# One projection matmul per image row, output bands added in memory, the maximum found by rows, and new call orders

### What does this kernel compute?

```python
def layer0(x):                       # drop a box around each channel's maximum
    T = one_hot_rows(top_k(sigmoid(w2 @ relu(w1 @ x.mean((2, 3)))), 38))
    max_idx = argmax(x.reshape(B * C, H * W), axis=1)
    mh, mw = max_idx // W, max_idx % W
    S = 1 - in_box(mh - 2, mh + 2, mw - 2, mw + 2)
    return where(T, x * S * (H * W / S.sum()), x)

def layer1(x):                       # layer 2 is alike, with other masks
    fs = fft2(einsum("mc,bchw->bmhw", w_in, x))       # 16 maps
    gain = gain_from_two_peaks(energy_by_angle(abs(fs)))
    return x + einsum("cm,bmhw->bchw", w_out, ifft2(fs * gain).real)

def layer3(x):
    x = x + bn(depthwise3x3(x)); x = x + ffn(x)
    x = x + windowed_attention(x)    # 7 x 7 windows, 4 heads
    x = x + bn(depthwise3x3(x)); return x + ffn(x)
```

### Which lines change?

The projection runs one matmul for each image row with all 48 columns (3 sets of 16 maps), even rows into partitions 0 to 55 and odd rows into 64 to 119, where it ran two of 24 columns. The row transform takes 28 rows of one parity (padded to 32) of two maps at a time. The second FFN's product is copied by ScalarE to one of two buffers and added to the stored output by a transfer with `accum_op`; the convolution's result is stored before. The maximum's place is found by a maximum over each row, the index of the row, a fetch of that row from memory by index, and the index in it. `expand` moved from the end of step i to the start of step i+1, and the calls in every `step_` are in a new order. Some buffers share memory now.

```diff
-PROW = 21
+PROW = 20
+HH = H // 2
...
-    tabs["cos"], tabs["sin"], tabs["nsin"] = pairs(cos), pairs(sin), pairs(-sin)
+    def by_parity(a):
+        rows = np.zeros((2, 2, 32, R2))
+        for t in range(2):
+            for m in range(2):
+                rows[t, m, :HH, m * H:(m + 1) * H] = a[t::2]
+        return rows.reshape(C, R2)
+
+    tabs["cos"], tabs["sin"], tabs["nsin"] = by_parity(cos), by_parity(sin), by_parity(-sin)
...
-        projw = sb("projw", [C, 2, 3, MP])
+        projw = sb("projw", [C, 3, NM])
...
-        proj_sb = sb("proj_sb", [SLOT + W, 3 * MP, H])
+        proj_sb = sb("proj_sb", [C, 3 * NM, 32])
         hid_b = sb("hid_b", [C, 2, 2, BPIX])
-        q_sb = hid_f[:, :, :].rearrange("p a b -> p (a b)")[0:R2, 0:2 * MP * KX].rearrange("p (a b c) -> p a b c", a=MP, b=2)
-        t_sb = sb("t_sb", [4 * KX, 2, 2, R2])[:, :, :, :]
+        ob_sb = sb("ob_sb", [C, 2, BPIX])
+        q_sb = hid_f[:, :, :].rearrange("p a b -> p (a b)")[:, 0:2 * MP * KX].rearrange("p (a b c) -> p a b c", a=MP, b=2)
+        t_sb = hid_f[:, :, :].rearrange("p a b -> p (a b)")[0:4 * KX, 0:4 * R2].rearrange("p (a b c) -> p a b c", a=2, b=2)
...
+        row_max, top_row = zjunk[:, 0:H], zjunk[:, SLOT:SLOT + W]
...
             def store(i, c):
-                pool.wait_ge(out_ready, i * NB + 2 * c + 2)
+                pool.wait_ge(x6_ready, i * NCH + c + 1)
                 pool.dma_start(y_d[i, :, c * CROW * W:(c + 1) * CROW * W],
-                               x6[:, c * CROW * W:(c + 1) * CROW * W]).then_inc(out_done, 16)
+                               x6[:, c * CROW * W:(c + 1) * CROW * W]).then_inc(x6_stored[c], 16)
+
+            def add_to_output(i, r):
+                pool.wait_ge(x6_stored[r // 2], (i + 1) * 16)
+                pool.wait_ge(out_ready, i * NB + r + 1)
+                pool.dma_start(y_d[i, :, r * BPIX:(r + 1) * BPIX], ob_sb[:, r % 2, :], accum_op=ALU.add).then_inc(out_done[r % 2], 16)
+
+            def gather_row(i):
+                pool.wait_ge(row_known, i + 1)
+                pool.indirect_dma_start(top_row, None, x_rows, bass.IndirectOffsetOnAxis(ap=row_at[:, 0:1], axis=0)).then_inc(row_in, 16)
...
+            def take_output(i, r):
+                act.wait_ge(ob_ps, i * NB + r + 1)
+                if r >= 2 or not first(i):
+                    act.wait_ge(out_done[r % 2], (i * (NB // 2) + r // 2) * 16)
+                A(ob_sb[:, r % 2, :], (BY, BQ)[r % 2][:, 0:BPIX], ACT.Copy).then_inc(out_ready, 1)
...
             def maximum(i):
                 dve.wait_ge(x_in, i * 16 + 16)
-                mark("m8", V.memset(m8[:, :], 0.0))
-                after("m8")
-                mark("m8", V.max(m8[:, :], img[:, :]))
+                mark("rowmax", V.tensor_reduce(row_max, imgv, AX.X, ALU.max))
 
             def where_maximum(i):
-                after("m8")
-                mark("i8", V.max_index(i8[:, :], m8[:, :], img[:, :]))
+                after("rowmax")
+                step(V.max(m8[:, :], row_max))
+                settle()
+                step(V.max_index(i8[:, :], m8[:, :], row_max))
+                settle()
+                step(V.tensor_copy(mh, i8[:, 0:1]))
+                settle()
+                V.scalar_tensor_tensor(row_at[:, :], mh, float(i * C * H), tab("rowbase")[:, 0:1], ALU.add, ALU.add).then_inc(row_known, 1)
...
-                after("i8")
-                step(V.tensor_copy(idx, i8[:, 0:1]))
+                dve.wait_ge(row_in, i * 16 + 16)
+                step(V.max_index(i8[:, :], m8[:, :], top_row))
                 settle()
-
-                step(V.tensor_scalar(zjunk[:, 0:H - 1], tab("rowstart"), idx, 0.0, ALU.is_le, ALU.add, accum_out=mh))
-                settle()
-                step(V.scalar_tensor_tensor(mw, mh, -float(W), idx, ALU.mult, ALU.add))
+                step(V.tensor_copy(mw, i8[:, 0:1]))
...
-            def ffn_add_b(i, r):
-                dve.wait_ge(ob_ps, i * NB + r + 1)
-                dve.wait_ge(x6_ready, i * NCH + r // 2 + 1)
-                o = x6[:, r * BPIX:(r + 1) * BPIX]
-                V.tensor_tensor(o, (BY, BQ)[r % 2][:, 0:BPIX], o, ALU.add).then_inc(out_ready, 1)
-
...
                 for h in range(PROW * b, min(PROW * b + PROW, H)):
-                    at = (h % PROW) * 3 * MP
+                    at, e = (h % PROW) // 2 * 3 * NM, (h % 2) * SLOT
                     if h % CROW == 0:
                         pe.wait_ge(x0_ready, i * NCH + h // CROW + 1)
-                    for g in range(2):
-                        ins = M(F[b][g * SLOT:g * SLOT + W, at:at + 3 * MP], x2v[:, 1 + h, 1:1 + W],
-                                projw[:, g, :, :].rearrange("p s m -> p (s m)"), start=True, stop=True)
+                    ins = M(F[b][e:e + W, at:at + 3 * NM], x2v[:, 1 + h, 1:1 + W],
+                            projw[:, :, :].rearrange("p s m -> p (s m)"), start=True, stop=True)
...
                 if k == 0:
                     pe.wait_ge(p_ready, i * 3 + 3)
-                else:
-                    pe.wait_ge(q_ready, i * 3 + k)
-                for a in range(MP // 2):
+                if k == 2:
+                    pe.wait_ge(q_ready, i * 3 + 1)
+                for a in range(MP):
                     for t in range(2):
-                        ps_, at = slice(t * SLOT, t * SLOT + W), k * MP + 2 * a
-                        ins = M(F[t][0:R2, a * 2 * KX:(a + 1) * 2 * KX], proj_sb[ps_, at:at + 2, :].rearrange("p m h -> p (m h)"),
+                        ps_, at = slice(t * SLOT, t * SLOT + W), k * NM + 2 * a
+                        ins = M(F[k % 2][t * SLOT:(t + 1) * SLOT, a * 2 * KX:(a + 1) * 2 * KX], proj_sb[ps_, at:at + 2, :].rearrange("p m h -> p (m h)"),
                                 tab("dftw")[ps_, :], start=True, stop=True)
...
             def step_(i, att, mid, front, pre):
                 j = i + 2
+                if mid:
+                    expand(i + 1, 0)
+                    expand(i + 1, 1)
+                    expand(i + 1, 2)
...
-                if front:
-                    expand(j, 0)
-                    expand(j, 1)
-                    expand(j, 2)
```

More of the change, by code:

```diff
@@ L349, in build @@
         out_ready = sem("out_ready")
-        out_done = sem("out_done")
+        row_known, row_in = sem("row_known"), sem("row_in")
+        out_done = [sem("out_done_even"), sem("out_done_odd")]
+        x6_stored = [sem(f"x6_stored{c}") for c in range(NCH)]
         n_const_loads = 9
@@ L421, in _ @@
                 nc.gpsimd.memset(t[:, :], 0.0)
-            for t in (x4w, dwcT):
+            for t in (x4w, dwcT, proj_sb):
                 nc.gpsimd.memset(t[:, :, :], 0.0)
@@ L448, in step_ @@
                     cubes_and_residual(i, r)
+                store(i, 0)
                 for c in range(NCH):
-                    store(i, c)
+                    if c + 1 < NCH:
+                        store(i, c + 1)
+                    add_to_output(i, 2 * c)
+                    add_to_output(i, 2 * c + 1)
+                if i + 3 < n_img:
+                    gather_row(i + 3)
+            for i in range(3):
+                gather_row(i)
             step_(0)
@@ L645, in step_ @@
                 if att:
[L646 removed]
+                    query_sixths(i, 0)
                     take_queries(i, 1)
[L648 to L655 removed]
+                    key_squares(i, 1)
+                    spread_values(i, 0)
+                    take_values(i, 0)
+                    scale_keys(i, 0)
+                    key_sixths(i, 1)
+                    query_squares(i, 1)
+                    take_kv(i, 0)
                 if mid:
                     conv_init_f(i + 1, 1)
+                    conv_init_f(i + 1, 2)
+                    conv_init_f(i + 1, 3)
                 if att:
                     spread_values(i, 1)
+                    query_sixths(i, 1)
+                    take_queries(i, 2)
+                    query_eps(i, 0)
                     take_values(i, 1)
[L661 to L666, removed]
                     key_squares(i, 2)
                     scale_keys(i, 1)
[L669 removed]
                     spread_values(i, 2)
                     take_values(i, 2)
+                    query_squares(i, 2)
                     key_sixths(i, 2)
@@ L692, in step_ @@
                 if att:
+                    take_kv(i, 2)
+                    take_queries(i, 4)
+                    query_sixths(i, 3)
+                    query_eps(i, 2)
                     query_squares(i, 4)
                     key_squares(i, 4)
+                    scale_keys(i, 3)
+                    spread_values(i, 4)
+                    take_values(i, 4)
                     query_sixths(i, 4)
[L696 to L701, removed]
                 if mid:
@@ L704, in step_ @@
                 if att:
+                    take_queries(i, 5)
                     take_kv(i, 3)
+                    key_sixths(i, 4)
+                    query_squares(i, 5)
                 if front:
@@ L766, in step_ @@
```

(194 more changed lines are left out.)

319 lines of the change are left out of this document (132 added, 187 removed).

### What did one profiled run look like?

How to read it: one execution, slowest core, us unless ns; L and a number is a source line. 1 busy time by engine, 2 the same in 40 slices (tenths; PEclk the granted TensorE clock), 3 DMA queues, 4 the chain that set the end, 5 groups by cost and what they waited for, 6 DMA issues and landing times.

```text
span 5106.8 us, 129587 instructions
## 1 busy us (share of the span) xinstructions
PE 4542.1 (89%) x50448; PEld 3225.3 (63%) x50448; DVE 4533.4 (89%) x9092; ACT 3197.6 (63%) x9735; POOL 677.7 (13%) x656
## 2 busy tenths in 40 slices
PE   4699999999999999999999989999989999988987
PEld 4466666666666666666666666666666666666655
DVE  4699999999999999999999999899999999999875
ACT  1266666566665566666577666566666667675555
POOL 1011111111111011111011111011111111111111
PEclk8799999999999999999999999999999999999998
DMA  1000011100011100010100010100011100101000
GB/s 58 20 21 27 20 33 33 33 21 27 20 33 33 33 16 32 21 33 33 33 17 31 20 33 33 33 16 32 21 33 33 33 24 24 33 21 33 20 14 14
DMA packets 83850, 140.19 MB, mean 27 GB/s; under 512 B 65953, under 2 KB 66579, under 8 KB 78995
## 3 DMA queue, kind: packets, MB, share of 16 engines
q1 hardware_dynamic: 73004, 80.52, 5.3%
q0 software_dynamic: 10240, 51.39, 2.5%
HBM read 67.64 MB, written 64.23 MB: 26 GB/s over the span
## 4 chain that ended last, share of the span: by engine, by line
PE 48%; DVE 32%; issue 7%; ACT 7%; DMA 3%; POOL 1%; SPq 1%; DVEq 0%; ACTq 0%; POOLq 0%
DVE yz L1249 8%; DVE work L1152 8%; PE FB L1762 5%; PE FB L1671 4%; PE FB L1754 4%; PE BM L1803 4%; PE QY L1861 3%; PE KV L1774 3%; PE KV L1844 2%; PE QY L1844 2%; PE FB L1714 2%; PE BM L1784 2%; PE FB L1741 2%; PE KV L1854 2%; DVE i L983 2%
## 5 line engine op out<-in xcount | busy, mean ns | idle before, releaser
L1152 DVE SCALAR_TENSOR_TENSOR work<-x2p,wts,work 128x784 f32<-128x784 f32 x1024 | 1081.2, 1061 | 9.5 <-ACT work L539 0.7
L1249 DVE SCALAR_TENSOR_TENSOR yz<-x5p,wts,yz 128x784 f32<-128x784 f32 x1024 | 1052.9, 1031 | 36.5 <-ACT yz L629 23.0
L437 POOL TENSOR_TENSOR k<-k 128x512 f32<-128x512 f32 x256 | 368.5, 1440 | 1752.7 <-ACT k L574 1431.0
L1884 PE MATMUL QY<-hid_b,wts 128*128 128x392 f32 x1024 | 389.3, 508 | 47.2 <-DVE x5p L1236 33.8
L443 POOL DMA_DIRECT2D out_dram<-yz x128 | 70.5, 551 | 2672.0 <-DVE yz L1260 2664.3
L1762 PE MATMUL FB<-hid_f,wts 128*128 128x392 f32 x1024 | 414.3, 529 | 6.5 <-DVE x4w L1166 3.0
L1754 PE MATMUL FB<-work,wts 128*128 128x392 f32 x1024 | 398.6, 512 | 12.5 <-DVE x2p L1137 9.8
L574 ACT ACTIVATE k<-k 128x128 f32<-128x128 f32 x1024 | 302.3, 301 | 141.8 <-DVE k L1179 135.0
L547 ACT ACTIVATE hid_f<-FB,b,wts 128x392 f32<-128x392 f32 x512 | 321.4, 677 | 83.3 <-PE FB L1754 75.0
L596 ACT ACTIVATE k<-k,kst 128x128 f32<-128x128 f32 x1024 | 327.3, 390 | 8.3
L1791 PE MATMUL KV<-wts,x4w 128*128 128x128 f32 x2048 | 296.8, 289 | 39.9 <-ACT vk L566 39.9
(11 more groups left out here) (239 smaller groups left out, 10221.1 us busy)
## 6 DMA issues: line engine op xcount, KB each, us to landing
img<-in_x_dram SPq DMA_DIRECT2D x32, 1568.0 KB, 6.8
out_dram<-yz POOLq DMA_DIRECT2D x128, 392.0 KB, 2.6
maps_dram<-xe_sb SPq DMA_DIRECT2D x128, 98.0 KB
scr<-maps_dram SPq DMA_DIRECT2D x256, 49.0 KB, 2.0
tabs<-in_tabs_dram SPq DMA_DIRECT2D x1, 1891.0 KB
wts<-in_wts_dram SPq DMA_DIRECT2D x1, 817.5 KB
img<-in_sel_dram SPq DMA_DIRECT2D x1, 306.2 KB
rows<-in_rows_dram SPq DMA_DIRECT2D x3, 64.0 KB
```

The lines of the kernel that those rows point to most:

```text
L437: nc.gpsimd.tensor_tensor(k3[:, r % 2, :, :], k2[:, :, :], k1[:, :, :], ALU.mult).then_inc(k3_ready, 1)
L1152: ins = V.scalar_tensor_tensor(d, x2v[:, c * CROW + dy:(c + 1) * CROW + dy, dx:dx + W], wat["dw0"][:, taps[k]:taps[k] + 1], d, ALU.mult, A ...
L1249: ins = V.scalar_tensor_tensor(d, x5v[:, c * CROW + dy:(c + 1) * CROW + dy, dx:dx + W], wat["dw1"][:, taps[k]:taps[k] + 1], d, ALU.mult, A ...
L1884: ins = M((BY, BQ)[r % 2][:, 0:BPIX], wat["f1w2"][:, j * C:(j + 1) * C], hid_b[:, r % 2, j, :], start=(j == 0), stop=(j == 1))
```

### How long did it take before?

| | before |
|---|---|
| median of 3 runs | 5093.27 us (5092.66 to 5100.4) |
| profiled execution | 5108.89 us |
| its span | 5106.8 us |
| TensorE matmuls busy | 4542.1 us (89%) |
| TensorE weight loads busy | 3225.3 us (63%) |
| VectorE busy | 4533.4 us (89%) |
| ScalarE busy | 3197.6 us (63%) |
| GpSimd busy | 677.7 us (13%) |
| moved by transfers | 140.19 MB, mean 27 GB/s |

### What happened to the run time?

The kernel now needs 3.0% less time.

The changed kernel takes 4942.57 us (median of 4 runs, 4931.39 to 4952.57), against 5092.97 us for the kernel before on the same chip. The ratio is 0.9703, with a 95% interval of 0.968 to 0.9725. The kernel is 150 us faster; 4890 us was predicted, with a range of 4790 to 5010.

A forecast was written before the change was run, and what follows sets the result against it. The prediction took TensorE to set the period: 4433 us busy plus 452 idle (565 less a fifth) make 4885, and a later tail of stores adds about 5, giving 4890 us, with a range of 4790 to 5010.

The forecast's parts named there:

- TensorE sets the period: Whole kernel: TensorE's busy time, about 110 us less of 4542, falls to 4433 us and sets the time.
- The projection, 76 to 101 us less: TensorE's projection: half of 3584 matmuls, with 48 columns at 56 to 70 ns, make 100 to 125 us.
- The row transform, 30 us less: TensorE's row transform: 1536 matmuls as 64x64 tiles at 44 ns each, 68 us instead of 97.7.
- the forecast's own terms: TensorE's work: projection 76 to 101 us less, row transforms 68 us instead of 97.7; taken as about 110 less.
- A fifth off TensorE's idle time, 113 us: TensorE's short waits for VectorE and ScalarE: idle time falls from 565 us to 452.
- the expansion, moved to the start of the next step: TensorE's expansion matmuls, moved behind the map transfers: part of the reason for taking a fifth off 565 us idle.
- VectorE shorter by 225 us: VectorE: last addition (140.9 us) goes, index search falls from 109.4 to about 25 us; about 4310 busy.
- ScalarE far from full: ScalarE: gains 256 copies at 0.55 us, 140 us, and still has room.
- The adding transfers as the strongest risk: Output: slow adding transfers hold ScalarE, then projection banks, 5 us more per image; with slow row transforms about 5150 us.
- The row transform, in the same risk at 127 ns a matmul: TensorE's row transforms, in the about 5150 us case: they don't overlap and stay at 127 ns each.

### Why was the prediction right, and where its sum was off?

**What the time came from.** The kernel became 150 us faster (5092.97 to 4942.57) first of all because TensorE has less to do: the projection runs one matmul of 48 columns per image row instead of two of 24, and costs 107.4 us of TensorE's time instead of 200.7. With that part alone undone, two matmuls a row again, the kernel took 5034.4 us, 92 more. How the rest divides isn't settled, because each other part has its price only in the new orders. With the last addition put back on VectorE alone the kernel took 4989.7 us, 47 more; but TensorE then waited 84.3 us for a free output bank, and only 26.2 us in the kernel before, where the same additions stood in the old orders. The short index search brought nothing by itself: with the search over 3136 elements put back at the start of the step, the kernel took 4925.2 us, no more than the changed one. With that long search between the taps of the second convolution, its place in the kernel before, it took 5066.3 us.

**TensorE sets the period: right for its own work, and only half of the mechanism.** The forecast was that TensorE's work would fall to 4433 us and that the time would follow it. It fell to 4439.3. With the projection split again its group cost 95.7 us more and the kernel took 92 us more, while VectorE was idle for 730.5 us of that run. But VectorE's work was paid too where TensorE waits for it: the long search between the taps cost 124 us, more than its 87.9 us of extra work.

**The projection, 76 to 101 us less: right,** 93.3. A matmul of 24 columns took 56 ns and one of 48 takes 60: 107.4 us over 1792. The moving columns had not set the pace. The weight load of 56 columns fits as what did: the loads of this line were busy for 193.2 of its 200.7 us, and are for 99.2 of the 107.4 now, and in the kernel before a matmul of one moving column with 64 weight columns took 70 ns (286.0 us over 4096). The weight loads of the projection, before and after:

```profile
L1671 PEld LDWEIGHTS FB<-projw,x2p 128*56 128x56 f32 x7168 | 193.2, 132 | 38.2 <-issue 38.0
```
```profile
L1704 PEld LDWEIGHTS FB<-projw,x2p 128*56 128x56 f32 x3584 | 99.2, 133 | 22.9 <-issue 21.4 <-DVE x2p L1097 1.4
```

No run changed the weights' width alone. The Trainium skill, page TensorEngine Tiling (Array Packing), section Instruction Overhead, says a matmul has an overhead of some 60 cycles, so that one column costs as much as 60; the step from 24 to 48 columns agrees with it.

**The row transform, 30 us less: wrong.** It cost 103.3 us instead of 97.7. I took 44 ns for each small matmul from the attention's product, which is also 64x64; it takes 67 (103.3 us over 1536). The attention's loop visits both row halves and both column halves of the array, four places in turn; the transform's loop visits only two, each row half with its own column half. That the two places are the reason was not tried. The Trainium skill says on the same page, section Key Properties, that different tiles can load and multiply in parallel. The product at 44 ns agrees with this; the transform at 67, on two such tiles, is no faster than the projection's 60 over the full height and shows no such gain. That TensorE's work as a whole still came out near the forecast (102.8 us less, against 110) is luck: the forecast's own terms add up to 106 to 131 us, and it took about 110, which with 30 for the row transform leaves 80 for the projection; that gave 93. Other groups, which the forecast left alone, fell by 15 together, the column transforms most (245.5 to 223.4 us).

**A fifth off TensorE's idle time, 113 us: the step that failed.** It fell by 70.5 us, from 564.7 to 494.2, and this 42 us is most of the distance from 4890 to 4942.6. The fifth had been a guess. The relief came where it was expected, at the attention's products: waits of 61.6 us for VectorE and 41.0 for ScalarE became 27.0 and none. But I counted the expansion, moved to the start of the next step, as a saving, and it was a loss: its waits went from 31.7 to 82.3 us, because the maps' transfer still lands after TensorE has run out of other work, and VectorE's share, 22.3 us, is new there. The place alone doesn't explain it: with the new operations in the old orders and the expansion back at the end of the step, it waited 89.5 us for the maps, and with the old operations in the new orders 46.0. How much each adds stays open.

**VectorE shorter by 225 us, ScalarE far from full: right, and worth less than it looks.** VectorE lost 234.9 us of work. Of these the search's is worth only what its place makes of it: between the taps of the second convolution it cost 124 us, at the start of the step nothing, with the same 4386 us of VectorE work in both. The last FFN waits for those taps, 105.9 us with the search among them and 28.1 with it moved away. After the last tap of a step it is VectorE that waits, 5.2 us for the next image's keys. Ahead of it neither engine alone sets the pace: the longer projection was paid there as well, with VectorE waiting 79.0 us instead of 6.8 for the attention's output product. The average shares of busy time, 91 and 92% in the steady stretch before, say nothing of this.

**The adding transfers as the strongest risk: rightly kept small.** They land in 4.4 us (median) and hold ScalarE for 86.9 us in all, 2.7 us an image, where the risk was put at 5; at most 18.8 us in the run reach TensorE as waits for a free bank. The row transform, in the same risk at 127 ns a matmul, stood at 67.

**The orders: a step that was missing.** The forecast let the new orders bring nothing of their own. All new operations in the old orders took 5203.4 us, 105 more than the kernel before, which took 5098.9 beside it; where ScalarE's copies stood in them was my choice, and wasn't varied. The three old operations in the new orders took 5217.6 us, 122 more than the 5095.8 of the kernel before, with the long search between the taps. So neither the operations nor the orders brought the gain alone: an order fits its operations.

### What carries over to other kernels?

Where two engines are each 90% busy, find for every stretch of a step which one the other waits for: the same 3.4 us of work cost 3.9 us an image before the last tap and nothing a few instructions behind it. When an operation is removed or moved to another engine, settle the call order again before judging it; with the old order a change can measure as a loss. Here a matmul with 56 weight columns cost 56 ns with 24 moving columns and 60 ns with 48, so small matmuls that share an operand are worth merging first.

### What did the runs show of the hardware?

TensorE's granted clock can fall though no single wait is long. In the kernel after, TensorE waited 1.53 us for the maps and then 0.85 us for VectorE between 2008.8 and 2019.2, and ran at half of full speed, 1.2 GHz of 2.4, in the window from 2020 to 2025:

```profile
2010.00:2015.00 5.00, 4.63 (x28) 3.00 (x28) 2.48 (x5) 3.04 (x17) 3.89 (x5) 1.00 0.69 88
2015.00:2020.00 5.00, 4.15 (x48) 2.81 (x48) 4.93 (x11) 4.97 (x19) 1.62 (x2) 0.97 0.00 0
2020.00:2025.00 5.00, 4.70 (x74) 3.86 (x73) 5.00 (x10) 5.00 (x17) 0.27 (x1) 0.50 0.01 3
2025.00:2030.00 5.00, 4.75 (x51) 3.79 (x52) 4.90 (x10) 4.97 (x19) 1.02 (x1) 0.85 0.01 2
```

The third number from the right is the granted clock. TensorE's timeline in the same stretch shows the price, one group of the same 16 matmuls in it and after it:

```profile
2023.80 1.16 PE L1863 MATMUL QY<-kbd,q 64*64 64x66 f32 x32
...
2037.83 0.70 PE L1863 MATMUL QY<-kbd,q 64*64 64x66 f32 x32
```

It repeats at the start of the next image's step (0.64 and 0.67 in the two windows from 2165 to 2175). The length of the waits alone doesn't decide it: between 2118 and 2129 TensorE waited 1.08, 0.72 and 0.71 us, and the granted clock stayed at 1.00. What else does stays open.

```profile
2115.00:2120.00 5.00, 3.92 (x14) 2.24 (x13) 4.90 (x20) 2.25 (x3) 0.00 (x0) 1.00 0.00 0
2120.00:2125.00 5.00, 4.17 (x13) 1.86 (x12) 4.79 (x14) 3.29 (x6) 0.00 (x0) 1.00 0.00 2
2125.00:2130.00 5.00, 4.29 (x20) 3.20 (x19) 5.00 (x7) 2.26 (x4) 0.55 (x1) 1.00 0.20 80
```

Equal matmul work took 114 us longer in the old orders. By estimate from the mean clocks, full-speed time lost was 0.058 of 5202.4 us there and 0.036 of 4933.5 us in the changed kernel, 124 us more, which is near it. Part of the difference between the two orders is therefore seen as matmul time, not as idle time.
